# Moving the unit loads ahead of the weight loads, with the moments, additions and fold moved to other steps, in a mixer and expert kernel

### What is the reference?

```
x = x + layernorm(mixer(layernorm(x)))          # x: [4, 2048, 512]
h = layernorm(x); xf = h.reshape(8192, 512)
xn = xf / rms(xf) * norm_weight
probs = softmax(xn @ router_weight.T + router_bias)
idx = top_k(logits.T, 512)                       # per expert, 16 experts
for e in range(16):
    y = gelu(xn[idx[e]] @ fc1[e].T + b1[e]) @ fc2[e].T + b2[e]
    output[idx[e]] += gates[e] * y
    gate_sums[idx[e]] += gates[e]
output = output / gate_sums        # where gate_sums > 0
x = x + layernorm(output)
```

### What does the change do?

On the sync engine, the load of unit 0 is asked for ahead of quarter 3 of the weights instead of behind it; that of unit 1 ahead of quarter 0 of the next expert instead of behind it; and that of unit 2 ahead of quarter 1 instead of behind it. On VectorE the moments of unit 1 move from step 10 to step 15; the third addition of an expert's result to its rows moves from step 0 to 1 and the fourth from step 1 to 2; and the fold of the token list goes from step 2 to 3, on TensorE and VectorE alike. ScalarE normalises unit 1 at step 1 of the next period instead of step 15. GpSimd does the scalars and additions of unit 1 at the start of the next period, and the scalars of unit 0 ahead of `read_rows`. Nothing is computed that was not computed before.

```diff
@@ sync engine
                 store_unit(e - 1, 0)
                 store_unit(e - 1, 1)
+                load_unit(e, 0)
                 quarter(e, 3)
-                load_unit(e, 0)
                 if not final(e):
                     if e > 0:
                         need(sp, y_read, CT * e)
                         sp.dma_start(b2[:, (e + 1) % 2], b2v[e + 1]).then_inc(b2_in[(e + 1) % 2], 16)
+                    load_unit(e, 1)
                     quarter(e + 1, 0)
                 store_unit(e - 1, 2)
                 if not final(e):
-                    load_unit(e, 1)
+                    load_unit(e, 2)
                     quarter(e + 1, 1)
-                    load_unit(e, 2)
@@ tensor engine
-                            if f == LIST_AT + 1:
+                            if f == LIST_AT + 2:
                                 fold_list(e + 1)
@@ scalar engine
-                        if f == 15:
-                            norm_unit(e, 1)
+                        if f == 1:
+                            norm_unit(e - 1, 1)
@@ vector engine
-                            if f == LIST_AT + 1:
+                            if f == LIST_AT + 2:
                                 list_of(e + 1)
...
                             if f == 0:
-                                for t in range(3):
-                                    add_to_rows(e - 1, 1 - j, t)
+                                add_to_rows(e - 1, 1 - j, 0)
+                                add_to_rows(e - 1, 1 - j, 1)
                             if f == 1:
+                                add_to_rows(e - 1, 1 - j, 2)
+                            if f == 2:
                                 add_to_rows(e - 1, 1 - j, 3)
-                            if f == 2:
                                 stats_late(e - 1, (0, 1))
...
-                        if f == 10:
+                        if f == 10 and late(e):
+                            take_gates(e, j)
+                        if f == 15:
                             stats_unit(e, 1)
-                            if late(e):
-                                take_gates(e, j)
@@ gpsimd engine
                 j = e % 2
+                scale_unit(e - 1, 1)
                 if late(e - 1):
                     write_rows(e - 1)
+                    add_unit(e - 1, 1)
                     scale_late(e - 1)
...
+                scale_unit(e, 0)
                 if late(e):
                     read_rows(e)
                 if late(e - 1):
                     add_late(e - 1)
                     write_out(e - 1)
-                scale_unit(e, 0)
-                scale_unit(e, 1)
                 if late(e):
                     read_x1(e)
                 add_unit(e, 0)
-                add_unit(e, 1)
```

### What does the profiler show before the change?

One profiled execution on the slowest core, in us unless ns is written; L12 is line 12 of the kernel. 1 busy time (PEld: TensorE's weight loads), 2 busy tenths in 40 slices (PEclk: granted clock), 3 DMA queues, 4 the chain that ended last, 5 costly groups with the idle time before them and its releaser, 6 DMA issues.

```text
span 2573.9 us, 32474 instructions
## 1 busy us (share of the span) xinstructions
PE 2285.3 (89%) x10471; PEld 1811.9 (70%) x10471; DVE 1802.9 (70%) x3269; ACT 1065.0 (41%) x1765; POOL 1325.4 (51%) x1552
## 2 busy tenths in 40 slices
PE   7998999999999305999999999899989998898896
PEld 4487777777777204888888777777777776776685
DVE  6673556556555586767777788778878787888675
ACT  4562322332322102444444455445444544454453
POOL 5611544645545402452434475765765856756633
PEclk9999999999999656999999999999999999999998
DMA  8984344334332502677677878889797887788772
GB/s 287 313 283 169 135 138 155 135 122 154 132 107 83 103 6 58 115 136 122 119 122 144 183 172 184 188 188 200 179 195 177 186 186 198 173 190 184 192 155 66
DMA packets 398100, 407.46 MB, mean 158 GB/s; under 512 B 36944, under 2 KB 304224, under 8 KB 391808
## 3 DMA queue, kind: packets, MB, share of 16 engines
q1 hardware_dynamic: 367568, 332.61, 54.4%
q0 software_dynamic: 27392, 71.70, 9.7%
q10 hardware_dynamic: 2992, 1.32, 0.2%
HBM read 290.60 MB, written 114.93 MB: 158 GB/s over the span
## 4 chain that ended last, share of the span: by engine, by line
PE 31%; DVE 14%; DMA 5%; SPq 3%; issue 3%; POOL 3%; ACT 2%; POOLq 0%; ACTq 0%; PEldq 0%
PE bank L1426 31%; DMA e_u_x<-x 5%; DVE e_hr L1601 3%; DVE e_w1t L1584 2%; DVE e_w L1596 2%; DVE e_w2t L1588 2%; DVE e_w L1594 1%; SPq L197 1%; SPq L196 1%; DVE e_xet L1635 1%; DVE e_hot_hi L1641 1%; ACT e_h L1506 1%; ACT e_hr L1508 1%; DVE e_u_six L1719 1%; POOL e_xe L1855 1%
## 5 line engine op out<-in xcount | busy, mean ns | idle before, releaser
L1426 PE MATMUL bank<-e_w,e_hr 128*128 128x512 f32 x3072 | 774.7, 404 | 77.3 <-DVE e_hr L1601 77.3
L1426 PEld LDWEIGHTS bank<-e_w,e_hr 128*128 128x128 f32 x3072 | 595.0, 195 | 213.3 <-DVE e_hr L1601 87.3
L1426 PE MATMUL bank<-e_xet,e_w 128*128 128x512 f32 x3072 | 737.8, 390 | 3.7 <-DVE e_xet L1635 3.7
L1426 PEld LDWEIGHTS bank<-e_xet,e_w 128*128 128x128 f32 x3072 | 578.7, 188 | 125.4 <-issue 4.1
L1855 POOL DMA_INDIRECT e_xe<-xn,e_idx_part x240 | 316.0, 1317 | 217.1 <-issue 166.6
L1506 ACT ACTIVATE e_h<-bank,b 128x512 f32<-128x512 f32 x256 | 176.0, 687 | 583.1 <-PE bank L1426 582.1
L1601 DVE TENSOR_TENSOR e_hr<-e_h,e_hr 128x512 fp32r<-128x512 f32 x256 | 216.0, 844 | 241.1 <-ACT e_hr L1508 241.1
L821 PE MATMUL bank<-m_xt,w_in 128*128 128x512 f32 x1536 | 373.8, 399 | 6.1 <-DVE m_xt L1004 6.1
L821 PEld LDWEIGHTS bank<-m_xt,w_in 128*128 128x128 f32 x1536 | 288.1, 189 | 74.2 <-DVE m_xt L1004 6.3
L1499 ACT CAST e_w<-e_w1t 128x512 fp32r<-128x512 f32 x256 | 158.3, 618 | 158.8 <-DVE e_w2t L1588 158.6
L821 PE MATMUL bank<-w_out,m_yr 128*128 128x512 f32 x768 | 189.5, 403 | 2.3 <-DVE m_yr L1060 2.2
(11 more groups left out here) (263 smaller groups left out, 2901.3 us busy)
## 6 DMA issues: line engine op xcount, KB each, us to landing
e_w1n<-in_L_ffn_fc_weight_dram SPq DMA_DIRECT2D x256, 256.0 KB, 7.0
e_w2n<-in_L_ffn_fc_weight_dram SPq DMA_DIRECT2D x256, 256.0 KB
raw<-decay SPq DMA_DIRECT2D x16, 1088.0 KB, 5.7
acc<-m_zero SPq DMA_DIRECT2D x16, 1056.0 KB, 5.4
e_u_ac<-acc SPq DMA_DIRECT2D x32, 528.0 KB, 8.7
xg<-in_L_attn_x_dram SPq DMA_DIRECT2D x16, 1024.0 KB, 7.9
x_turned<-at_in SPq DMA_DIRECT2D x16, 1024.0 KB, 4.9
at_in<-x_turned SPq DMA_DIRECT2D x16, 1024.0 KB, 5.5
```

Of the source, the lines that this page charges most:

```text
L1426: ins = pe.matmul(bank, w, m, start=first_mm and n == 0, stop=last_mm and n == len(ops) - 1)
```

### How long did it take before?

| quantity | value |
|---|---|
| median of 3 runs | 2576.07 us |
| profiled execution, own time | 2575.64 us |
| its span in the profile | 2573.9 us |
| TensorE matmul busy | 2285.3 us (89%) |
| VectorE busy | 1802.9 us (70%) |
| GpSimd busy | 1325.4 us (51%) |
| ScalarE busy | 1065.0 us (41%) |
| data moved | 407.46 MB |

### What was expected?

TensorE was taken to set the pace in experts 4 to 15. Per period 4.8 + 2.4 + 2.0 - 0.8 - 1.0 = 7.4 us, over eleven periods 81 us: 2576 - 81 = 2495 us, 80% range 2468 to 2530.

### Faster or slower?

The kernel now needs 1.7% less time.

| quantity | before | after |
|---|---|---|
| median | 2575.7 us (4 runs) | 2531.18 us (4 runs, 2530.7 to 2533.01) |
| ratio to before | | 0.983, 95% interval 0.9813 to 0.9847 |
| span of the profiled execution | 2573.9 us | 2529.3 us |
| TensorE matmul busy | 2285.3 us | 2277.7 us |
| VectorE busy | 1802.9 us | 1813.0 us |

The change makes the kernel 44.5 us faster. The forecast was 2495 us with a range from 2468 to 2530: the way was right, the gain was little more than half of it, and the time lies 1.2 us outside the range.

A forecast was written before the change was run, and what follows sets the result against it.

The forecast's parts named there:

- the 91.7 us wait of VectorE for the unit: VectorE's 7.94 us wait for unit 1, 11 times, would go; TensorE would regain 4.8 us idle and 2.4 us slow matmuls a period.
- the 2.0 us gap at the fold: TensorE's 2.01 us idle at the fold, behind three VectorE additions, would go with the fold one step later.
- the next limit at that step: The same VectorE step would then need the gathered tokens, last transfer issued at 1820.66, there near 1823.6.
- the remainder at the gathers: TensorE, due at 1824.5, would idle about 0.4 to 1 us for the gathered tokens, counted as 0.8, with no clock fall expected.
- One landing time, 2.9 us: The gathered tokens' last transfer was taken to land in 2.9 us, as gathers of gates did.
- that place slack: GpSimd's unit 1 additions, moved to the front of the period, would fall where VectorE has slack.
- the last gap: Near 1839.04, 1.58 us idle before; VectorE's 6.04 us operation under GpSimd's four additions would cost 1 us a period more.

### Why the prediction got the direction right and the gain too large

**The main cause.** The kernel is 44.5 us faster because VectorE no longer stops ahead of step 11 of each late period for a unit of rows asked for 3 us before its use, and because the fold of the token list no longer waits for additions on VectorE. The stop in one period of the trace before, for the unit asked for at 1815.70:

```profile
1826.59 1.29 DVE L1719 BATCH_NORM_STATS2 e_u_six<-e_u_ac 128x6 f32<-128x512 f32 x2 [7.94 <-DMA e_u_x<-x]
```

Before, TensorE lost 85.2 us at that step and 25.4 us at the fold, over 11 periods, as idle time and as matmuls slowed behind it. After, it loses 36.6 us at that step, now for the gathered tokens, and nothing at the fold. It gives back 20.3 us in the last steps of the period, where GpSimd's additions hold up VectorE and ScalarE. With the loads in front of the weights alone the kernel took 2563.7 us, 10.5 us less than before. With all of the change but those loads it took 2543.9 us, 32 us less. With all but the fold and the row additions it took 2546.9 us, 27 us less. So no single part carries the gain. The early loads pay 10 to 13 us and the fold with its additions about 18 us. Some 14 us would be left for unit 1's moments, scalars and additions at other places, if the parts simply added; these moves were not tried apart, and the runs show that the parts do not simply add. Either the early loads or the later moments take VectorE's wait for the unit away: it is gone in the kernel with the loads alone, and gone in the one with all but the loads.

**Right: which waits go.** The prediction said that the 91.7 us wait of VectorE for the unit and the 2.0 us gap at the fold would vanish. Both did. It also named the next limit at that step, the tokens' gathers.

**Wrong: the remainder at the gathers.** This step failed most. The prediction let TensorE idle only 0.8 us a period for the gathered tokens, with no fall of the clock. The loss is 3.3 us: 36.6 us in 11 periods, of which 10.1 us are matmuls at a lower clock. So about 28 of the 36 us by which the time lies above the forecast are here. Turning the tokens one step later took all of the loss at that step away and made the kernel 22 us faster, 2508.3 us. Three things were left out.

- The gains were added up as if apart. TensorE was taken to be due at step 11 as in the old trace, with the fold's gap still in it, while the same sum counted that gap as closed. With the loads alone moved, and so the gap still there, the loss at this step was 22.2 us; with the whole change it is 36.6 us. The tokens do not come as much sooner as TensorE does. With the fold and its additions put back, TensorE loses 2.8 us a period at the fold, but the tokens are turned only 1.6 us later, counted from the start of the token list's matmuls (means of nine periods), and the loss at the gathers fell from 36.6 to 19.5 us, 17 of the 31 us that the gap itself then cost.
- One landing time, 2.9 us, was taken for all. From the start of the last gather to the tokens' use it was 2.9 us in one period (1806.35 to 1809.27), but up to 5.2 us in the nine middle periods, with a median of 3.7, and 7.3 and 7.9 us in the first and the last.
- The gathers start later where GpSimd's moved additions stop VectorE ahead of the token indices. The prediction called that place slack. In one period the two additions of unit 1 and VectorE's operation beside them were:

```profile
1766.26 2.56 POOL L1893 TENSOR_TENSOR e_u_x<-e_u_x,e_u_ac 128x512 f32<-128x512 f32 x2
```

```profile
1767.16 2.22 DVE L1601 TENSOR_TENSOR e_hr<-e_h,e_hr 128x512 fp32r<-128x512 f32 x1 [0.92 <-ACT e_hr L1508]
```

Such an operation takes 0.69 us elsewhere. Of the nine middle periods, six have one of 2.0 to 3.2 us there, and their first gather starts 30.6 to 33.1 us behind the list. In the three without one it starts 30.1 to 30.5 us behind it. How much of the loss this makes was not tried by itself.

**Wrong: the last gap.** The prediction had VectorE's 6 us operation under GpSimd's four additions cost 1 us a period more. The losses of the last steps grew by 20.3 us in 11 periods, 1.8 us each, so 9 us more than forecast. The missing piece was slack. Where step 11 costs TensorE much, 85.2 us before and 67.8 us with all but the loads, the last steps cost 15.5 and 10.2 us. Where it costs little, 22.2 us with the loads alone and nothing with the tokens turned later, they cost 56.3 and 66.7 us. What the early stop no longer takes comes back in good part at these additions. These additions also come later behind the list, at 75.3 us against 71.8 us (medians), and ScalarE's first preset, which needs them done, waited 58.9 us in 9 periods. The new order on GpSimd puts the scalars of unit 0 in front of them; whether that is the reason was not tried. ScalarE's wait is only part of the cause. With the presets moved behind it the last steps cost 22.7 us less, but 17.1 us of that came back at the gathers and elsewhere, and the kernel gained only 7 us (2524.3 us). VectorE was then stopped by the same additions in all ten periods, where it had been in eight. With tokens and presets both later the time was 2501.6 us, and TensorE still lost 37.5 us there. The Trainium skill, page "SBUF — State Buffer", section "Who interferes with whom", says that a VectorE instruction with two inputs in SBUF contends with a GpSimd instruction that reads SBUF. The traces agree: 0.7 us operations with two tiles as inputs last 3.99 to 6.23 us under these additions. That these last stops would go if GpSimd's additions did was not tried.

### What carries over to other kernels?

Price the waits that a change removes one after the other in the order of the period, not as a sum: closing an early gap moves the engine up against the next chain that does not move as far, here the gathers, and about half of its worth was lost there. A long stop also hides what other engines' work costs, so look for operations that are far longer than their kind beside it, and count them as costs once the stop is gone. When a wait and a blocked engine cover the same microseconds, removing one leaves the other, so do not name either as the cause alone.

### What did the runs show of the hardware that was not expected?

- **A VectorE operation stays stopped across several GpSimd operations.** Under one run of four additions of 1.28 us each, a 0.7 us operation lasts 4.3 to 6.2 us, to some 0.6 us behind the end of the fourth, and does not get in between two additions. Some of these operations are recorded as begun 0.5 us ahead of the first addition (1827.34 against 1827.82) and still end behind the fourth. The Trainium skill, page "SBUF — State Buffer", section "SBUF: two separate sides", has the shared pair of ports held by whichever operation starts first, for its whole instruction, while the other fully blocks. The rows agree that VectorE is held up in full, and show it held up over all four GpSimd instructions; they do not agree that the first to start goes first, as far as GpSimd's recorded starts can be trusted.
- **The length of a gap did not decide whether TensorE's clock fell.** In the changed kernel the matmuls behind a gap of 2.93 us ran at full speed, and those behind 1.82 us did not (22 matmuls in 6.90 us):

```profile
2006.91 3.02 PE L1426 MATMUL bank<-e_w,e_hr 128*128 128x512 f32 x12 [2.93 <-DVE e_hr L1601]
...
2025.35 6.90 PE L1426 MATMUL bank<-e_w,e_hr 128*128 128x512 f32 x22 [1.82 <-DVE e_hr L1601]
```

- **The gathers took longer to land with a unit's 1 MB on the way.** From the start of the last gather to the tokens' use the median of nine periods was 5.5 us with the unit loads behind the weights and 3.7 us with them in front. The last gather was issued at nearly the same place, 60.3 and 59.5 us behind the list (medians). The DMA queues were not empty in the second case either: a unit's store asked for at 1799.39 took 9.1 us to land there. So the early loads earn their 10 to 13 us at the gathers, where TensorE loses 36.6 us with them and 67.8 us without (the last steps give most of that back, 35.8 against 10.2 us), and not by the wait for the unit, which the later moments remove by themselves.
